# First layer norm of an audio block: batch statistics on VectorE, normalisation on ScalarE, work in groups of seven positions

## The diff under test

The first layer norm takes the form of the second. VectorE makes the statistics of each position with one instruction (`bn_stats` over 64 channels, 21 to a chunk), joins them in five small operations (`stats_of`), and turns the deviation into a scale and a bias (`scales_of`). ScalarE applies them with one activation for each position (`norm`, seven to a group). Transposes and projections alternate by groups of seven: transposes of group g, then the projection of group g-1, with two pairs of PSUM banks for the transposes and two for the projections. Tiles and semaphores of the old form are dropped (not shown), and `stats_of`, `scales_of`, `std` and `norm` are shared by both layer norms.

```diff
@@ -365,7 +358,7 @@
             scale_b = vecs[:, 5, :].unsqueeze(2).broadcast_to([P, C, CL])
             pool.wait_ge(s_vecs, 16 * 6)
             for c in range(CHUNKS):
-                pool.wait_ge(s_ln, c + 1)
+                pool.wait_ge(s_ln, GPC * (c + 1))
                 pool.tensor_tensor(us3[:, :, 1 + c * CL:1 + (c + 1) * CL],
                                    xp1[:, c * CL:(c + 1) * CL, 0:C].rearrange("p l d -> p d l"),
                                    scale_b, ALU.mult).then_inc(s_us, 1)
@@ -488,31 +481,28 @@
             pe.wait_ge(s_wcat, 1)
             pe.wait_ge(s_y, NG)
 
-            for c in range(CHUNKS):
-
-                pe.wait_ge(s_ln, c + 1)
-                if c > 0:
-                    pe.wait_ge(s_uTc, GPC * c)
-                for k in range(GPC):
-                    if c > 0 and k + 1 < GPC:
-
-                        pe.wait_ge(s_projc, GPC * (c - 1) + k + 2)
-                    t = banks(2 * k, 2)
-                    for j in range(GL):
-                        last = pe.transpose(t[0:C + 1, j * P:(j + 1) * P],
-                                            xp1[:, (GPC * c + k) * GL + j, 0:C + 1], ident[:, :])
-                    last.then_inc(s_uT, 1)
-                for k in range(GPC):
-                    pe.wait_ge(s_uTc, GPC * c + k + 1)
-                    g = GPC * c + k
-                    if c > 0:
-
-                        pe.wait_ge(s_projc, g - GPC + 1)
-                    t = banks((2 * k + 6) % 8, 2)
-                    for j in range(GL):
-                        last = pe.matmul(t[:, j * P:j * P + NPROJ], uT[:, k, j * P:(j + 1) * P], wcat[:, :],
-                                         start=True, stop=True)
-                    last.then_inc(s_proj, 1)
+            def project(g):
+
+                pe.wait_ge(s_uTc, g + 1)
+                if g >= 2:
+                    pe.wait_ge(s_projc, g - 1)
+                t = banks(4 + 2 * (g % 2), 2)
+                for j in range(GL):
+                    last = pe.matmul(t[:, j * P:j * P + NPROJ], uT[:, g % GPC, j * P:(j + 1) * P], wcat[:, :],
+                                     start=True, stop=True)
+                last.then_inc(s_proj, 1)
+
+            for g in range(NG):
+                pe.wait_ge(s_ln, g + 1)
+                if g >= 2:
+                    pe.wait_ge(s_uTc, g - 1)
+                t = banks(2 * (g % 2), 2)
+                for j in range(GL):
+                    last = pe.transpose(t[0:C + 1, j * P:(j + 1) * P], xp1[:, g * GL + j, 0:C + 1], ident[:, :])
+                last.then_inc(s_uT, 1)
+                if g > 0:
+                    project(g - 1)
+            project(NG - 1)
             pe.wait_ge(s_projc, NG)
             with pe.Fori(0, NDC) as c:
 
@@ -637,32 +627,37 @@
             act.wait_ge(s_gnvar, 1)
             act.activation(gn[:, 2:3], gn[:, 1:2], ACT.Sqrt, bias=eps[:, 0:1]).then_inc(s_gnsd, 1)
 
-            def square(n):
-
-                act.wait_ge(s_cen, n + 1)
-                if n > 0:
-                    act.wait_ge(s_var, n)
-                act.activation(sq, cen[:, n % 2], ACT.Square).then_inc(s_sq, 1)
-
-            def deviation(n):
-
-                act.wait_ge(s_var, n + 1)
-                act.activation(ln_s[:, 2, :], ln_s[:, 1, :], ACT.Sqrt, scale=1.0 / C, bias=eps[:, 1:2]
-                               ).then_inc(s_sd, 1)
-
-            def uT_copies(n):
-                for k in range(GPC):
-
-                    act.wait_ge(s_uT, GPC * n + k + 1)
-                    act.activation(uT[:, k, :], banks(2 * k, 2)[0:C + 1, 0:GL * P], ACT.Copy
-                                   ).then_inc(s_uTc, 1)
-
-            for n in range(CHUNKS):
-                square(n)
-                if n > 0:
-                    uT_copies(n - 1)
-                deviation(n)
-            uT_copies(CHUNKS - 1)
+            def std(n, c):
+
+                span = slice(CL * c, CL * (c + 1))
+                act.wait_ge(s_stat, n * CHUNKS + c + 1)
+                act.activation(lsm[:, 4, span], lsm[:, 3, span], ACT.Sqrt, scale=1.0 / C, bias=eps[:, 1:2]
+                               ).then_inc(s_std, 1)
+
+            def norm(n, g, done):
+
+                act.wait_ge(s_nmr, n * CHUNKS + g // GPC + 1)
+                for l in range(GL * g, GL * (g + 1)):
+                    last = act.activation(xp1[:, l, 0:C], hg[:, l, :], ACT.Identity, scale=lsm[:, 5, l:l + 1],
+                                          bias=lsm[:, 6, l:l + 1])
+                last.then_inc(done, 1)
+
+            def uT_copy(g):
+
+                act.wait_ge(s_uT, g + 1)
+                if g >= GPC:
+                    act.wait_ge(s_proj, g - GPC + 1)
+                act.activation(uT[:, g % GPC, :], banks(2 * (g % 2), 2)[0:C + 1, 0:GL * P], ACT.Copy
+                               ).then_inc(s_uTc, 1)
+
+            std(0, 0)
+            norm(0, 0, s_ln)
+            for g in range(NG):
+                if g % GPC == 0 and g // GPC + 1 < CHUNKS:
+                    std(0, g // GPC + 1)
+                if g + 1 < NG:
+                    norm(0, g + 1, s_ln)
+                uT_copy(g)
 
             act.wait_ge(s_aexp, 16)
             act.activation(a_exp[:, 0, :], a_log[:, :], ACT.Exp).then_inc(s_acols, 1)
...
@@ -740,13 +720,13 @@
                                ps[:, 6 + g % 2, 0:GL * E].rearrange("p (l n) -> p l n", n=E), ACT.Copy
                                ).then_inc(s_lgc, 1)
 
-            std(0)
-            norm(0)
+            std(1, 0)
+            norm(1, 0, s_ln2)
             for g in range(NG + 1):
                 if g % GPC == 0 and g // GPC + 1 < CHUNKS:
-                    std(g // GPC + 1)
+                    std(1, g // GPC + 1)
                 if g + 1 < NG:
-                    norm(g + 1)
+                    norm(1, g + 1, s_ln2)
                 if g < NG:
                     uT2_copy(g)
                 if g > 0:
@@ -848,50 +828,53 @@
                 ch.link(dve.scalar_tensor_tensor(out=h, in0=h, scalar=0.0, in1=gtmp,
                                                  op0=ALU.max, op1=ALU.add))
 
-            def centre(n, c):
-
-                if n > 0:
-
-                    dve.wait_ge(s_cen, n)
-                h = hg[:, CL * c:CL * (c + 1), :]
-                ch.link(dve.tensor_reduce(ln_s[:, 0, :], h, AX_X, ALU.add))
-                ch.link(dve.tensor_scalar(ln_s[:, 3, :], ln_s[:, 0, :], 1.0 / C, None, ALU.mult))
-                dve.tensor_tensor(cen[:, n % 2], h, ln_s[:, 3, :].unsqueeze(2).broadcast_to([P, CL, C]), ALU.subtract
-                                  ).then_inc(s_cen, 1)
-
-            def normalise(n, c):
-
-                dve.wait_ge(s_sq, n + 1)
-                dve.tensor_reduce(ln_s[:, 1, :], sq, AX_X, ALU.add).then_inc(s_var, 1)
-                dve.wait_ge(s_sd, n + 1)
-                ch.link(dve.reciprocal(ln_s[:, 0, :], ln_s[:, 2, :]))
-                dve.wait_ge(s_cen, n + 1)
-                dve.tensor_tensor(xp1[:, CL * c:CL * (c + 1), 0:C], cen[:, n % 2],
-                                  ln_s[:, 0, :].unsqueeze(2).broadcast_to([P, CL, C]), ALU.mult
-                                  ).then_inc(s_ln, 1)
-
-                dve.wait_ge(s_ln, n + 1)
-
-            def proj_copies(c):
-                for g in range(GPC * c, GPC * (c + 1)):
-
-                    dve.wait_ge(s_proj, g + 1)
-                    t = banks((2 * (g % GPC) + 6) % 8, 2)[:, 0:GL * P].rearrange("p (l n) -> p l n", n=P)
-                    dve.tensor_copy(dt.rearrange("p (d s) -> p d s", s=S)[:, :, 1 + GL * g:1 + GL * (g + 1)],
-                                    t[:, :, 0:C].rearrange("p l n -> p n l")).then_inc(s_dve, 1)
-                    dve.tensor_copy(bc[:, :, 1 + GL * g:1 + GL * (g + 1)],
-                                    t[:, :, C:NPROJ].rearrange("p l n -> p n l")).then_inc(s_projc, 1)
-                    ch.at = ch.at + 1
+            def stats_of(n, c):
+
+                for l in range(CL * c, CL * (c + 1)):
+                    dve.bn_stats(lstat[:, l, :], hg[:, l, :]).then_inc(s_dve, 1)
+                ch.at = ch.at + CL
+                dve.wait_ge(s_dve, ch.at)
+                span = slice(CL * c, CL * (c + 1))
+                even, odd = lstat[:, span, 1], lstat[:, span, 4]
+                dve.tensor_tensor(lsm[:, 0, span], even, odd, ALU.add).then_inc(s_dve, 1)
+                dve.tensor_tensor(lsm[:, 2, span], lstat[:, span, 2], lstat[:, span, 5], ALU.add).then_inc(s_dve, 1)
+                ch.at = ch.at + 2
+                ch.link(dve.tensor_tensor(lsm[:, 1, span], even, odd, ALU.subtract))
+                ch.link(dve.scalar_tensor_tensor(out=lsm[:, 1, span], in0=lsm[:, 1, span], scalar=C / 4.0,
+                                                 in1=lsm[:, 1, span], op0=ALU.mult, op1=ALU.mult))
+                dve.tensor_tensor(lsm[:, 3, span], lsm[:, 1, span], lsm[:, 2, span], ALU.add).then_inc(s_stat, 1)
+
+            def scales_of(n, c):
+
```

(38 more changed lines are left out.)

## What the kernel has to compute

```python
def _layernorm(x, axis=-1, eps=1e-05):
    m = jnp.mean(x, axis=axis, keepdims=True)
    v = jnp.var(x, axis=axis, keepdims=True)
    return (x - m) / jnp.sqrt(v + eps)
...
h = _L0_tok_ref(x, ...)                 # (128, 63, 64): conv, group norm, leaky gate
h = h + _L0_attn_ref(_layernorm(h), ...)
h = h + _L0_ffn_ref(_layernorm(h), ...)
...
# inside _L0_attn_ref, u is the normalised h
dt_input = u @ W_dt.T + b_dt            # 64 -> 64
B_vec = u @ W_B.T + b_B                 # 64 -> 16
C_vec = u @ W_C.T + b_C                 # 64 -> 16
```

## Baseline

| what | value |
|---|---|
| time, median of 3 runs | 989.24 us (985.98 to 989.91) |
| the profiled execution: its own time | 993.16 us |
| the profiled execution: its span | 991.2 us |
| busy in the span: TensorE, VectorE, ScalarE, GpSimd | 57%, 62%, 32%, 57% |
| group norm of the first chunk begins on VectorE | 50.83 us |
| first transpose of normalised positions begins | 71.04 us |
| last copy of a projection begins | 114.18 us |
| first VectorE statistics of the second layer norm | 483.40 us |

### One profiled run, no edit

How to read it: one execution, slowest core, us unless ns; L and a number is a source line. 1 busy time by engine, 2 the same in 40 slices (tenths; PEclk the granted TensorE clock), 3 DMA queues, 4 the chain that set the end, 5 groups by cost and what they waited for, 6 DMA issues and landing times.

```text
span 991.2 us, 9107 instructions
## 1 busy us (share of the span) xinstructions
PE 560.6 (57%) x2036; PEld 366.5 (37%) x2036; DVE 614.1 (62%) x996; ACT 318.5 (32%) x525; POOL 562.6 (57%) x399
## 2 busy tenths in 40 slices
PE   5817802555665655655495000099999999991000
PEld 4817600111211211211195000077777777771000
DVE  1398279999999999999759998033333333335111
ACT  2203563444444544444383000033333333330000
POOL 1011134997898799699100587777700577305774
PEclk9955655776977778697655555555555555555555
DMA  7999994000000000000000030178887898861211
GB/s 266 291 108 84 58 44 1 1 1 0 0 0 0 0 0 0 0 0 0 0 1 1 18 93 25 42 190 224 226 201 201 213 218 223 217 167 37 53 44 45
DMA packets 154222, 81.56 MB, mean 82 GB/s; under 512 B 102018, under 2 KB 148994, under 8 KB 154178
## 3 DMA queue, kind: packets, MB, share of 16 engines
q1 hardware_dynamic: 110514, 64.32, 35.8%
q10 hardware_dynamic: 35600, 8.47, 3.9%
q0 software_dynamic: 8064, 8.27, 3.7%
HBM read 58.31 MB, written 31.13 MB: 90 GB/s over the span
## 4 chain that ended last, share of the span: by engine, by line
PE 32%; POOL 30%; DVE 17%; issue 13%; ACT 3%; DMA 2%; SPq 1%; POOLq 0%; DVEq 0%; ACTq 0%
PE ps L602 13%; POOL hh_ring L408 11%; PE ps L591 9%; POOL w_ring L383 7%; POOL sorted_rows L431 6%; POOL xt L439 6%; PE ps L581 3%; DVE hh_ring L953 3%; PE ps L463 2%; PE ps L530 2%; PE ps L513 2%; DVE mi L1020 1%; DMA x_w<-sorted_rows 1%; DVE w_ring L1008 1%; DVE mx L1016 1%
## 5 line engine op out<-in xcount | busy, mean ns | idle before, releaser
L530 PE MATMUL ps<-hh_ring,ident 128*128 128x512 f32 x272 | 181.8, 807 | 173.1 <-POOL hh_ring L408 147.8
L439 POOL DMA_INDIRECT xt<-expert_out,slot_i x126 | 123.1, 977 | 139.0 <-DMA expert_out<-x_w 101.2
L431 POOL DMA_INDIRECT sorted_rows<-xp,slot_i x126 | 130.4, 1035 | 113.4 <-DVE slot_i L1062 76.2
L530 PEld LDWEIGHTS ps<-hh_ring,ident 128*128 128x128 f32 x272 | 58.0, 233 | 296.4 <-POOL hh_ring L408 210.0
L383 POOL TENSOR_TENSOR w_ring<-xt,bc 128x1024 f32<-128x1024 f32 x64 | 154.1, 2412 | 22.7 <-DVE xt L916 22.7
L408 POOL TENSOR_TENSOR hh_ring<-hh_ring,bc 128x1024 f32<-128x1024 f32 x60 | 141.9, 2366 | 39.5 <-DVE hh_ring L953 31.6
L953 DVE TENSOR_TENSOR_SCAN hh_ring<-ps,w_ring 128x1024 f32<-128x1024 f32 x64 | 145.9, 2279 | 0.1
L602 PE MATMUL ps<-x_w 128*128 128x64 f32 x504 | 140.0, 434 | 0.0
L602 PEld LDWEIGHTS ps<-x_w 128*128 128x128 f32 x504 | 116.5, 321 | 28.0 <-issue 28.0
L1089 DVE TENSOR_SCALAR x_w<-ps,x_w 128x128 f32<-128x128 f32 x126 | 44.2, 351 | 111.7 <-PE ps L591 111.7
L699 ACT ACTIVATE ps<-dt_t,a_exp 128x1024 f32 (+1 forms) x64 | 71.5, 1118 | 117.2 <-DVE w_ring L925 117.2
(11 more groups left out here) (153 smaller groups left out, 612.3 us busy)
## 6 DMA issues: line engine op xcount, KB each, us to landing
x_w<-packed SPq DMA_DIRECT2D x252, 128.5 KB
sorted_rows<-pad_rows SPq DMA_DIRECT2D x2, 4032.0 KB, 19.3
x_w<-sorted_rows SPq DMA_DIRECT2D x42, 192.0 KB, 3.5
expert_out<-x_w ACTq DMA_DIRECT2D x126, 64.0 KB
packed<-in_L_ffn_W SPq DMA_DIRECT2D x3, 2048.0 KB, 49.3
x_w<-in_x SPq DMA_DIRECT2D x7, 448.0 KB, 8.5
packed<-in_L_ffn_b SPq DMA_DIRECT2D x1, 2048.0 KB, 78.9
sorted_rows<-xp,slot_i POOLq DMA_INDIRECT x126, 2.1
```

What stands on the lines that cost most here:

```text
L431: pool.indirect_dma_start(out=sorted_rows[k], out_offset=bass.IndirectOffsetOnAxis(ap=slot_i[:, k, l:l + 1], axis=0), in_=xp1[:, l, 0:C], ...
L439: pool.indirect_dma_start(out=y[:, l, :], out_offset=None, in_=expert_out[k], in_offset=bass.IndirectOffsetOnAxis(ap=slot_i[:, k, l:l + 1] ...
L530: last = pe.matmul(ps[:, i, :], ident[:, :], hh_ring[:, buf, i * BANK:(i + 1) * BANK], start=(k < 0), stop=(k == N - 1), skip_group_check= ...
```

## On the chip

Change in run time: +0.23%.

The change did not make the kernel faster. Over 42 runs each the median went from 988.55 us (984.63 to 992.61) to 990.81 us (988.29 to 993.97); the ratio is 1.0023, 95% interval 1.0015 to 1.0031, so about 2 us slower. In a later session ten more runs of the changed kernel against 26 of the kernel before gave 1.0008 (0.9989 to 1.0027), which does not exclude that the two are equal. The profiled execution after took 990.07 us, with a span of 988.3 us.

A forecast was written before the change was run, and what follows sets the result against it. VectorE bounds the stretch up to 71 us, then mostly TensorE at the lower clock. Its last projection ends at 113.1 us, near 108 with full-clock stretches, against 113.6: 5 us saved, giving 984.3 us, range 979 to 989.

The forecast's parts named there:

- About 20 us of VectorE passes leave, batch statistics and activations on ScalarE come in: First layer norm: about 20 us of VectorE passes go; 3 x 2.75 us of statistics and nine times 2.42 us on ScalarE come.
- The first transpose 0.6 us earlier, the first projection 24.8 us after the start of group norm: First layer norm: TensorE starts at 70.4 us, 0.6 earlier; the first projection starts near 75.6 us instead of 77.96.
- Nine projections and seven transposes without a wait, 37.5 us at the lower clock: TensorE after its first projection starts: no waits, 27.7 + 9.8 = 37.5 us at the lower clock, ending at 113.1 us.
- Two stretches of full clock should fall into the new run too, and take off 2 to 3 us each: TensorE's projections and transposes: two full-clock stretches as before, 2 to 3 us off each, limited by ScalarE; end near 108 us.
- Slower if the hand-overs stall at each group and the clock stays low, 993 us: Hand-over by sevens: half a microsecond lost per group, end near 117.6 us, time 993 us; slower by over 0.5%: chance 0.08.

## Review

### Why the prediction was wrong

The forecast was 984.3 us (979 to 989), 5 us faster than the kernel before; measured were 990.81 us, 0.23% slower than its median of 988.55. The forecast gave a chance of 0.45 to a time within 0.5% of the kernel before, and there it fell; the forecast time itself rested on a clock that did not come.

**The cause.** The change does not gain the 5 us because from its first projection on it is bound by TensorE, and its order, seven transposes and then seven positions' projections by turns, leaves TensorE at the lower of its two clock levels (granted clock 0.50, 1.2 GHz) from 71 to 115 us in both of its traces. The order before, 21 transposes and then the projections of 21, had stretches of full clock in both of its own traces. With that order put back under the new normalisation the kernel took 986.01 us in place of 991.39, measured in the same session, and in the traces the stretch from group norm to the state-space work took 55.45 us in place of 63.96. With the order by sevens kept and only 28 useless transposes added, so that twice 21 stand in a row, it took 980.29 us and the stretch 54.34. TensorE had more to do, and by the ratios to the kernel before in each session (0.9893 against 1.0008) the kernel was 11 us faster than with the change alone.

In the first trace of each kernel the account nearly closes. The first projection came 2.29 us sooner after the start of group norm (24.84 us against 27.13), and the stall of 2.31 us before the second chunk's projections is gone: 4.60 us gained. Lost are the 4.1 us that full clock had saved before, 3.3 in the last projections (6.01 us, the others 9.27 and 9.25) and 0.86 in the second row of transposes (3.85 us, the first 4.71), and 0.83 us of an interruption that the third point below describes.

Point by point:

- *About 20 us of VectorE passes leave, batch statistics and activations on ScalarE come in.* Right in price: 2.75 us for the statistics of 21 positions (2.76 measured), 2.42 for seven activations (2.43). VectorE was busy for 49.3 us between 50 and 115 us before and for 41.9 after.
- *The first transpose 0.6 us earlier, the first projection 24.8 us after the start of group norm.* Right: 0.58 us and 24.84.
- *Nine projections and seven transposes without a wait, 37.5 us at the lower clock.* Nearly right: 114.44 - 76.47 = 37.97 us. Seven projections and seven transposes take 4.43 us from one start to the next (90.60, 95.03, 99.46 us), where the forecast had 3.08 + 1.4 = 4.48; its 1.4 stands in no row (4.71 / 3 is 1.57), and the two errors cancel, because the rows of the profile overlap. Undisturbed that makes 7 x 4.43 + 6.13 = 37.14 us. The other 0.83 came with one small VectorE operation on 128x21 that took 2.60 us instead of 0.18, while GpSimd's 3.35 us multiplication ran beside it. The scales of the second chunk came late, and TensorE's weight loads stood for 0.25 us before a group of transposes; VectorE's copies of the first projections stood behind the same operation, and the matmuls paused for 0.24 us before a projection. The page "SBUF — State Buffer" of the Trainium skill (section "SBUF: two separate sides") says that VectorE and GpSimd share one pair of ports as an exclusive lock, held for a whole instruction. The two durations agree with it: the small operation ended at 81.53 us, the multiplication at 81.49.
- *Two stretches of full clock should fall into the new run too, and take off 2 to 3 us each.* This is the step that failed: the term of about 5 us measured 0. There was no full clock in four traces with that order and no added row (two of the change, one with 140 useless transposes ahead of the stretch, one with the old normalisation). I had two examples from an order that the change removes and carried them over. Without this term the forecast's sum puts the last projection at 113.1 us against 113.6 before, half a microsecond of gain, and the interruption of the point above takes that too. (With it, the sum puts the end near 108, a gain of 5.6 us; the forecast took 5.)
- *Slower if the hand-overs stall at each group and the clock stays low, 993 us.* The clock stayed low; the stalls did not come.

The second layer norm of the old kernel could have warned me. It already goes by sevens, and between 496 and 530 us TensorE is busy for 33.97 of the 34 us at a granted clock of 0.50. In the first trace of before, the clock rose at 90.7 and 107.8 us, both times at the end of a row of 21 transposes. Not every such row raises it: of the six in the two traces of before, three did.

The page "TensorE: Matmul & The Clock Gate" of the Trainium skill (section "Why this matters for your kernels") advises keeping TensorE busy continuously to reach the full clock. Here that was not enough: it was busy for all of the 24 us from 90 to 114 at a granted clock of 0.50. The measurement decides. Being busy with this mixture did not raise the clock; with longer rows of transposes in it, it rose. Other work can raise it too: later in the same trace TensorE started on four multiplications of 128x512 at 119.22 us, and the clock was full from 122.7.

**What stays open.** Why the median is 2.3 us slower, and not only no faster, is not shown. The stretches account for 0.04 to 1.3 us of it (63.92 and 62.69 us before, 63.96 twice after), and as a whole the profiled executions of before were the slower ones (spans of 991.2 and 992.0 us against 988.3 and 990.3). Either an unprofiled execution of before has more full clock on average than its two traces show, or the loss lies where no trace shows it. Also open is what about a row of 21 transposes the clock responds to, and why the same row raises it in one execution and not in another; row lengths between 7 and 21 were not tried.

### What to carry to other kernels

When a stage is bound by TensorE, read the granted clock in windows of about a microsecond before pricing it, and ask which order of instructions the clock rises behind; regrouping can cost what the removed work was to bring. A clock stretch seen under one order is not a term for the sum of another. Where a stage sits at the lower clock although TensorE never pauses, try transposes in longer rows, even useless ones: here 28 of them brought 11 us. The largest such stage of this kernel was left alone: from 700 to 800 us TensorE is busy for 99.23 of 100 us at a granted clock of 0.50 in the kernel before. Whether another order raises it there was not tried.

### What the runs showed of the hardware that was not expected

- TensorE stayed at a granted clock of 0.50 through 38 us of work with no pause over 0.3 us (76.5 to 114.4 us), and through 34 us of the second layer norm.
- Once up, the clock held through pauses in some cases: from 90.6 to 107.7 us in the run with the chunk order, with idle times of 1.09 and 1.34 us before groups of transposes. It also fell in the middle of unbroken work: at 111.2 us in the first trace of before, 3.4 us after it had risen, with TensorE busy throughout.
- After TensorE stopped it fell some 2 to 5 us later (stopped at 48.4 and fell at 53.2 us in the first trace of before; 66.2 and 69.6 with the 140 useless transposes; 105.9 and 107.7 with the chunk order).
- 140 transposes in a row ran at full clock for their whole 15 us.
- The four executions with the added rows lie within 1.1 us (979.89 to 980.96), ten of the kernel before in the same session within 7.4 (987.73 to 995.08). Four are few.
